# One 128-node span per edge group in the two edge sums, gathers listed without a loop

### Which function is being tuned?

```python
# layer 0: sum of sparse neighbour rows, divided by the degree
msg = h_sparse[src]
summed = segment_sum(msg, dst, num_segments=n)
deg = segment_sum(ones(E), dst, num_segments=n)
neigh = summed / maximum(deg, 1.0)[:, None]

# layer 1: attention over the edges (and a loop at each node)
logits = a_src[src] + a_dst[dst]
logits = where(logits >= 0, logits, 0.2 * logits)
seg_max = segment_max(logits, dst, num_segments=n)
ex = exp(logits - seg_max[dst])
denom = segment_sum(ex, dst, num_segments=n)
alpha = ex / (denom[dst] + 1e-16)
out = segment_sum(alpha[:, :, None] * h[src], dst, num_segments=n)
out = relu(out.reshape(n, HEADS * C) + bias)
```

### What does the change do?

Each group now names 128 consecutive nodes that begin at its first destination, not two aligned blocks. A node's place in the span is its number modulo 128 (so the span is "turned"), and nodes 128 or more beyond the first get a code out of reach of the selector. The selector is half as wide, TensorE makes one product for each tile, and VectorE adds the one result twice, to two neighbouring blocks of the accumulator, each time scaled by a column of 0 and 1 that picks the rows of that block. In layer 0 ScalarE builds the selector. In layer 1 VectorE joins the two blocks of the attention table, and ScalarE writes the exponentials twice, to PSUM for VectorE's product and beside the rows. In all three stages the gathers are listed one by one with indices read straight from `src_i`. The setup gains steps that make the codes; the padding edges go to node N.

```diff
-        def gather_groups(pool, sems_, table, idx, into, width, tiles, groups):
...
-                pool.tensor_copy(idx[half][:, 0:count * tiles],
-                                 src_i[:, bass.ds(g * tiles, count * tiles)]).then_inc(s_ix, 1)
...
+        def gather_groups(pool, s_free, s_arr, table, into, width, tiles, groups):
+            for g in range(groups):
+                s = g % SLOTS3
                 pool.wait_ge(s_free, g + 1)
                 pitch = into[s].shape[1] // tiles
                 for k in range(tiles):
                     pool.indirect_dma_start(
                         into[s][:, k * pitch:k * pitch + width], None, table,
-                        bass.IndirectOffsetOnAxis(ap=at[:, s * tiles + k:s * tiles + k + 1],
+                        bass.IndirectOffsetOnAxis(ap=src_i[:, g * tiles + k:g * tiles + k + 1],
                                                   axis=0)).then_inc(s_arr[s], 16)
...
+                def coded(out, d, far, low, high):      # setup, for rows and for columns
+                    done(dve.tensor_single_scalar(low, d, P - 1, ALU.bitwise_and))
+                    done(dve.tensor_tensor(high, d, low, ALU.subtract))
+                    done(dve.scalar_tensor_tensor(high, high, float(P), far, ALU.add, ALU.mult))
+                    done(dve.tensor_tensor(out, high, low, ALU.add))
...
+        def add_turned(dve, acc, lo, g, width, bank, added):
+            for half in range(2):
+                av = acc[:, bass.ds(lo * width + half * width, width)]
+                dve.scalar_tensor_tensor(av, bank[:, 0:width], turn[half][:, bass.ds(g, 1)], av,
+                                         ALU.mult, ALU.add).then_inc(added, 1)
...  layer 0: VectorE's selector goes, ScalarE's comes
-                    dve.tensor_tensor(S[s][:].rearrange("p (k d) -> p k d", k=GT),
-                                      iota[:].unsqueeze(1).broadcast_to([P, GT, WIN * P]),
-                                      dst_rel[:, cols(g, GT)].unsqueeze(2).broadcast_to([P, GT, WIN * P]),
-                                      ALU.is_equal).then_inc(s_sel, 1)
...
+            @block.scalar
+            def _(act):
+                def select(g, s, i):
+                    act.wait_ge(s_mm, g + 1)
+                    hold(act)
+                    for k in range(GT):
+                        ins = act.activation(S[s][:, k * P:(k + 1) * P], iota[:], ACT.Abs,
+                                             bias=dst_code[:, bass.ds(g * GT + k, 1)], scale=-1.0)
+                    ins.then_inc(s_abs, 1)
+                    act.wait_ge(s_abs, g + 1)
+                    act.activation(S[s][:], S[s][:], ACT.Relu, bias=1.0, scale=-1.0).then_inc(s_sel, 1)
...  both sums, TensorE
-                    for j in range(WIN):
-                        mm = sum_rows(pe, lambda k: S[s][:, k * WIN * P:(k + 1) * WIN * P], G[s], AW, j * P,
-                                      psum[2 * s + j])
-                    mm.then_inc(s_mm, 1)
+                    pe.wait_ge(s_acc, g * 2 + 1)
+                    sum_rows(pe, S[s], G[s], AW, psum[s]).then_inc(s_mm, 1)
...  layer 1, ScalarE
+                    act.activation(weights_of(s), lg[s][:], ACT.Exp).then_inc(s_ex, 1)
                     act.activation(G[s][:].rearrange("p (k w) -> p k w", w=MSG)[:, :, D:MSG],
-                                   lg[s][:].rearrange("p (k h) -> p k h", h=HEADS), ACT.Exp).then_inc(s_ex, 1)
+                                   lg[s][:].rearrange("p (k h) -> p k h", h=HEADS), ACT.Exp).then_inc(s_exg, 1)
...  layer 1, VectorE (weights_of(s) lies in PSUM)
+                    dve.tensor_scalar(AMw[s][:], AM3[:, bass.ds(lo * AP3, AP3)], turn[0][:, bass.ds(g, 1)], None,
+                                      ALU.mult).then_inc(s_amh, 1)
...
+                    dve.tensor_scalar(T[:], drow[s][:], node_id[:, 0:1], None, ALU.is_equal).then_inc(s_T, 1)
+                    dve.wait_ge(s_amh, g + 1)
+                    dve.scalar_tensor_tensor(AMw[s][:], AM3[:, bass.ds(lo * AP3 + AP3, AP3)], turn[1][:, bass.ds(g, 1)],
+                                             AMw[s][:], ALU.mult, ALU.add).then_inc(s_amw, 1)
...
                     hv = Gv[:, :, 0:D].rearrange("p k (h c) -> p k h c", c=C)
-                    wv = Gv[:, :, D:MSG].unsqueeze(3).broadcast_to([P, GT, HEADS, C])
+                    wv = weights_of(s).rearrange("p (k h) -> p k h", h=HEADS).unsqueeze(3).broadcast_to(
+                        [P, GT, HEADS, C])
                     dve.tensor_tensor(hv, hv, wv, ALU.mult).then_inc(s_wt, 1)
```

More of the change, by code:

```diff
@@ L38 @@
 SLOTS3 = 3
-WIN, WIN32 = 2, 3
+WIN32 = 3
 NORM = 5
@@ L134, in program @@
         ident = sb(ctx, "ident", [P, P])
-        iota = sb(ctx, "iota", [P, WIN * P])
+        iota = sb(ctx, "iota", [P, P])
         block_neg = sb(ctx, "block_neg", [P, NT])
@@ L138, in program @@
         src_i = sb(ctx, "src_i", [P, NG * GT], I32)
-        shift = sb(ctx, "shift", [P, 1])
-        dst_rel = sb(ctx, "dst_rel", [P, NG * GT])
-        base = sb(ctx, "base", [P, NG])
+        dst_code = sb(ctx, "dst_code", [P, NG * GT])
+        turn = [sb(ctx, "turn_low", [P, NG]), sb(ctx, "turn_high", [P, NG])]
         base32 = sb(ctx, "base32", [P, MG])
@@ L211, in program @@
             lo_b = [sb(st, "lo_b", [P, NG * 4], I32), sb(st, "lo_b32", [P, MG * 4], I32)]
-            ids = sb(st, "ids", [P, WIN * P], I32)
+            ids = sb(st, "ids", [P, P], I32)
+            base = sb(st, "base", [P, NG])
+            start_in = sb(st, "start_in", [P, NG], I32)
+            low_r = sb(st, "low_r", [NG, GE], I32)
+            far_r = sb(st, "far_r", [NG, GE])
+            high_r = sb(st, "high_r", [NG, GE])
+            low_c = sb(st, "low_c", [P, NG * GT], I32)
+            far_c = sb(st, "far_c", [P, NG * GT])
+            high_c = sb(st, "high_c", [P, NG * GT])
             s_tail = sem(st, "tail_zeroed")
@@ L251, in _ @@
                                         pattern=[[-1, P]], channel_multiplier=1))
-                for dst, step, per_partition in ((iota, 1, 0), (node_id, P, 1), (block_neg, -P, 0)):
+                for dst, step, first_, per_partition in ((iota, 1, 0, 0), (node_id, P, 0, 1), (block_neg, -P, -P, 0)):
                     wide = dst.shape[1]
-                    done(pool.iota(ids[:, 0:wide], pattern=[[step, wide]], base=0, channel_multiplier=per_partition))
+                    done(pool.iota(ids[:, 0:wide], pattern=[[step, wide]], base=first_,
+                                   channel_multiplier=per_partition))
                     done(pool.tensor_copy(dst[:], ids[:, 0:wide]))
@@ L262, in _ @@
                 dve.wait_ge(s_ld, 96)
[L263 to L273, removed]
+                def coded(out, d, far, low, high):
[3 more added lines that the diff above has]
+                    done(dve.tensor_tensor(out, high, low, ALU.add))
@@ new lines, in _ @@
+                r = rng[0]
+                done(dve.tensor_reduce(r[:, 0:1], rows[0][:], AX.X, ALU.min))
+                done(dve.tensor_reduce(r[:, 1:2], rows[0][:], AX.X, ALU.max))
+                done(dve.tensor_copy(r[:, 3:4], r[:, 0:1]))
+                done(dve.tensor_tensor(r[:, 2:3], r[:, 1:2], r[:, 0:1], ALU.subtract))
+                done(dve.tensor_copy(first[0][:], r[:, 0:1]))
+                done(dve.tensor_single_scalar(r[:, 0:3], r[:, 0:3], 7, ALU.arith_shift_right))
+                done(dve.tensor_scalar(r[:, 1:3], r[:, 1:3], 1.0, None, ALU.add))
@@ new lines, in _ @@
+                done(dve.tensor_scalar(far_r[:], rows[0][:], first[0][:], float(P), ALU.subtract, ALU.is_ge))
+                coded(rel[0][:], rows[0][:], far_r[:], low_r[:], high_r[:])
+                r = rng[1]
+                done(dve.tensor_reduce(r[:, 0:1], rows[1][:], AX.X, ALU.min))
+                done(dve.tensor_reduce(r[:, 1:2], rows[1][:], AX.X, ALU.max))
+                done(dve.tensor_single_scalar(r[:, 0:2], r[:, 0:2], 5, ALU.arith_shift_right))
+                done(dve.tensor_scalar(r[:, 1:2], r[:, 1:2], 1.0, None, ALU.add))
@@ L274, in _ @@
+                done(dve.tensor_tensor(r[:, 2:3], r[:, 1:2], r[:, 0:1], ALU.subtract))
+                done(dve.tensor_copy(r[:, 3:4], r[:, 0:1]))
+                done(dve.tensor_scalar(first[1][:], r[:, 0:1], 32.0, None, ALU.mult))
+                done(dve.tensor_scalar(rel[1][:], rows[1][:], first[1][:], None, ALU.subtract))
                 dve.sem_inc(s_rng, 1)
                 dve.wait_ge(s_rld, 64)
-                done(dve.tensor_scalar(base[:], lo_b[0][:].rearrange("p (g f) -> p g f", f=4)[:, :, 0], float(P), None,
-                                       ALU.mult))
+                starts = lo_b[0][:].rearrange("p (g f) -> p g f", f=4)[:, :, 3]
@@ L278, in _ @@
+                dve.wait_ge(s_po, 8)
+                done(dve.tensor_copy(base[:], starts))
+                done(dve.tensor_single_scalar(start_in[:], starts, P - 1, ALU.bitwise_and))
```

(144 more changed lines are left out.)

14 lines of the change are left out of this document (1 added, 13 removed).

### Where does the old version spend its time?

The page is one execution under the profiler, slowest core; times in us unless marked ns, Lnnn a source line. Parts: engine busy times, 40 slices in busy tenths (PEclk is TensorE's granted clock), DMA queues, the critical chain, the costliest instruction groups (busy, mean ns, idle before and its releaser), DMA issues. The chain is left out here.

```text
span 2807.3 us, 35689 instructions
## 1 busy us (share of the span) xinstructions
PE 1670.0 (59%) x8162; PEld 1378.0 (49%) x8163; DVE 1142.9 (41%) x2897; ACT 743.3 (26%) x1619; POOL 1418.2 (51%) x1504
## 2 busy tenths in 40 slices
PE   2537777777634899901443333435777777741995
PEld 1225556555533788701333333324666566541994
DVE  4852222222226333367434343335333344456224
ACT  1100000000014222200344444434444444410342
POOL 0047777777500222161477777757777777720000
PEclk9878888888855999955655555557899889875997
DMA  2023333333280111121211111114444444411001
GB/s 76 30 62 88 88 90 89 89 89 92 60 295 19 50 59 56 53 80 34 55 27 26 26 27 26 28 19 111 111 113 110 110 112 112 112 40 38 0 0 46
DMA packets 126398, 192.81 MB, mean 69 GB/s; under 512 B 37228, under 2 KB 86730, under 8 KB 126368
## 3 DMA queue, kind: packets, MB, share of 16 engines
q0 software_dynamic: 55360, 118.60, 16.7%
q1 hardware_dynamic: 58304, 57.09, 6.6%
q10 hardware_dynamic: 12704, 16.80, 1.7%
HBM read 169.44 MB, written 22.90 MB: 69 GB/s over the span
## 5 line engine op out<-in xcount | busy, mean ns | idle before, releaser
L460 PE MATMUL banks<-G,S 128*128 128x257 f32 (+1 forms) x3136 | 831.4, 430 | 341.0 <-DMA G<-t_neigh,idx 180.7
L460 PEld LDWEIGHTS banks<-G,S 128*128 128x128 f32 x3136 | 671.9, 217 | 486.5 <-issue 325.5
L412 POOL DMA_INDIRECT G<-t_gat,idx x392 | 450.0, 1148 | 130.4 <-issue 115.4
L412 POOL DMA_INDIRECT G<-t_neigh,idx x392 | 442.5, 1129 | 129.0 <-issue 110.3
L412 POOL DMA_INDIRECT GA<-t_as,idx x392 | 370.7, 946 | 136.9 <-issue 109.1
L1292 PE MATMUL banks<-ident,ga_rep 128*128 128x128 f32 x784 | 203.0, 440 | 323.5 <-ACT ga_rep L1267 323.5
L1292 PEld LDWEIGHTS banks<-ident,ga_rep 128*128 128x128 f32 x784 | 174.6, 328 | 352.0 <-DVE macc L1335 207.4
L1310 DVE CUSTOM_DVE_ANT_0 off<-off,banks 128x512 bf16<-128x512 bf16 x294 | 186.6, 684 | 302.4 <-PE banks L1292 302.4
L178 ACT ACTIVATE rstd<-rstd 128x25 f32<-128x25 f32 x6 | 1.4, 225 | 785.2 <-DVE rstd L171 785.2
L525 DVE TENSOR_TENSOR acc<-acc,banks 128x514 f32 x49 | 33.9, 691 | 422.7 <-PE banks L460 422.7
L1275 ACT ACTIVATE off<-drow,id_big 128x512 bf16<-128x512 int16 x294 | 189.1, 706 | 0.0
(11 more groups left out here) (270 smaller groups left out, 2181.9 us busy)
## 6 DMA issues: line engine op xcount, KB each, us to landing
W<-in_L_ffn_w ACTq DMA_DIRECT2D x2, 8192.0 KB, 38.6
drow<-t_rel SPq DMA_DIRECT2D x98, 128.0 KB, 2.9
drowb<-t_rel SPq DMA_DIRECT2D x49, 256.0 KB, 3.4
t_moe<-yout SPq DMA_DIRECT2D x58, 128.0 KB, 1.7
G<-t_neigh,idx POOLq DMA_INDIRECT x392, 2.8
GA<-t_as,idx POOLq DMA_INDIRECT x392, 2.4
G<-t_gat,idx POOLq DMA_INDIRECT x392, 2.8
t_gat<-HL SPq DMA_DIRECT2D x25, 130.0 KB, 2.8
```

The costliest lines, as they stand in the source:

```text
L412: pool.indirect_dma_start(into[s][:, k * pitch:k * pitch + width], None, table, bass.IndirectOffsetOnAxis(ap=at[:, s * tiles + k:s * tiles ...
L460: mm = pe.matmul(bank[:, 0:width], S(k)[:, at:at + P], rows_[:, k * width:(k + 1) * width], start=(k == 0), stop=(k == GT - 1))
```

### What were the times without the change?

| What | Value |
|---|---|
| Time, median of 3 runs | 2812.19 us (2811.11 to 2814.13) |
| Span of the profiled execution, first to last instruction | 2807.3 us |
| TensorE busy, mean granted clock | 1670.0 us (59%), 0.762 |
| VectorE / ScalarE busy | 1142.9 us (41%) / 743.3 us (26%) |
| GpSimd busy | 1418.2 us (51%) |
| GpSimd busy from 500 to 600 us (neighbour sum) | 77.97 us |
| GpSimd busy from 1500 to 1600 us (maximum) | 73.64 us |
| GpSimd busy from 2100 to 2200 us (weighted sum) | 77.96 us |
| TensorE busy and clock in the same three stretches | 71.39 us at 0.85; 39.36 us at 0.50; 70.87 us at 0.93 |

### Faster or slower?

Faster: a run takes 7.2% less time than it did.

The changed kernel takes 2609.42 us (median of 4 runs, 2608.62 to 2611.67) against 2811.65 us: a ratio of 0.928, 95% interval 0.9268 to 0.9296, so 7.2% or 202 us less. The forecast was 2622 us, 2590 to 2690. The profiled execution took 2609.24 us, its span is 2607.6 us.

The account below looks back on a forecast made before the run. The prediction took GpSimd's gathers to bound all three edge stages. From 2812 us it took 151 for shorter gathers and 54 for index copies, and added 15 for setup and short VectorE operations: 2622 us, range 2590 to 2690.

Parts of the forecast that it names:

- GpSimd bounds the edge stages, TensorE does not: All three edge stages: GpSimd issues 1,176 gathers almost back to back; halving TensorE's products saves almost nothing by itself.
- An operand in PSUM frees the gathers: Two edge sums: without long VectorE operations with both inputs in SBUF, gathers return to 946 ns, saving 151 us.
- priced this at 79 us: Layer 1 weighting product: if it still holds gathers up despite PSUM, 79 us come back, time about 2700 us.
- The index copies cost 54 us: GpSimd's index copies: 18 us busy and 56 us of waits go, 20 us of issue gaps stay; 54 us saved.
- The new steps in the setup cost about 10 us: Setup: making the codes adds some ten VectorE steps, estimated at 10 us.
- Short VectorE operations keep some of the delay: Gathers: about 5 us more may be lost to short VectorE operations that stay.
- The way to a slower kernel: Before 1,176 gathers: code fetch grows issue gaps from 0.3 to 0.6 us, 353 us more, about 2975 us; slower: chance 0.04.
- the sum: Whole kernel: 2812 - 151 - 54 + 15, about 2622 us.

### Why was the prediction right?

The main cause of the 202 us is that VectorE no longer holds up GpSimd's gathers. GpSimd sets the pace of all three edge stages, and in the two sums a VectorE operation of 2.29 us with both inputs in SBUF stretched one gather in nearly every group (46 and 48 in the 49 groups of each sum) from 0.95 to between 1.9 and 3.1 us. The change gives one of these operations to ScalarE and one an operand in PSUM. Done alone, on the kernel before, that took 2664.9 us against 2808.2 us, 143 us less; the mean gather of the two sums fell from 1,129 and 1,148 ns to 947 and 963 ns. The other cause is the straight list of gathers without index copies: alone, it took 61 us off. The two add up to 204 us.

Point by point:

- GpSimd bounds the edge stages, TensorE does not. Right. With TensorE's products made twice in the changed kernel, so that it has the work of before, the ratio to the kernel before stayed at 0.928. The new one-block span, the most visible part of the change, gave next to no time by halving the products: some 5 us at the ends of the two sums, after the last gather.
- An operand in PSUM frees the gathers. Right, and this was the uncertain step: it was read from one gather that overlapped an add from PSUM and took 0.94 us. That gather could not show it, because it had begun 0.57 us before the add. In the same stretch of the kernel before, a gather that was under way when a selector build began, with both inputs in SBUF, took 0.95 us as well; only the next one, which began during the build, was stretched:

```profile
515.03 0.95 POOL L412 DMA_INDIRECT G<-t_neigh,idx  x1 [0.30 <-issue]
515.22 2.29 DVE L506 TENSOR_TENSOR S<-iota,dst_rel 128x2048 f32<-128x2048 f32 x1 [0.18 <-issue]
516.28 2.05 POOL L412 DMA_INDIRECT G<-t_neigh,idx  x1 [0.30 <-issue]
```

So on that one row the step was luck. The trace before did hold the evidence: 24 gathers of the neighbour sum began during an add from PSUM, and all took 0.94 to 0.95 us. What proves it for the product is a run. With the weights of the product put back into SBUF, and nothing else changed but the wait for them, the time rose from 2609 to 2682 us and the mean gather of the weighted sum from 959 to 1,144 ns, at the same 2.29 us for the product. The prediction priced this at 79 us; it was 73 us, or 76 us by the ratios to the kernel before.

- The index copies cost 54 us. Right in kind: with the straight list alone the kernel before took 2747.2 us, 61 us less, of which 5 us were shorter gathers in the two sums.
- The new steps in the setup cost about 10 us. The layer norm behind the setup began 8.3 us later (41.8 against 33.5 us), the first gather 7.7 us later.
- Short VectorE operations keep some of the delay, about 5 us. Right: the gathers at 949 and 959 ns, against 946 ns, make 392 x (0.003 + 0.013) = 6 us.
- The way to a slower kernel, that a straight list of 1,176 gathers must be fetched as code and doubles the gaps, did not come about: the gap was 0.305 us on average, as before.

What the sum left out is most of why the time came out 13 us under it: outside the way from first to last gather, and past the setup, the span lost another 9 us, most of it after the last gather of each of the two sums: from there to the next layer norm 27.9 us became 24.6 us, and 49.0 us became 45.8 us. The sum treated the stages as if they ended with their last gather. Behind it TensorE's last group is waited for, and with half the products it fell from 8.91 to 5.28 us and from 10.18 to 6.61 us; with the products made twice, 2.0 and 3.3 us of this came back.

The Trainium skill, in the page "SBUF — State Buffer", section "Who interferes with whom", says that a VectorE instruction with two SBUF inputs contends with a GpSimd instruction that reads SBUF, and that one with at most one SBUF input, outside the two-port modes, does not. The traces agree: a gather, which reads its indices from SBUF, took 2.66 us when it began during the product with both inputs in SBUF, and 0.95 us during the one with an input in PSUM. The same section reports a probe in which a tensor_tensor did not stall a DMA, and gives as an inferred reason that descriptor generation needs the write interface of the port pair that VectorE and GpSimd share. For the gathers of this kernel the outcome of that probe does not hold: a tensor_tensor with both inputs in SBUF did hold them up. Which interface they wait for no run here shows, nor whether the comparison that makes T, with one wide input, ran in a two-port mode when it held gathers up to 1.21 us.

### What carries over to other kernels?

Where GpSimd issues gathers back to back, look at the mean length of one beside its median: 1,129 against 946 ns said that a few were held up, and the timeline showed by which operation. Judge an operation by the gathers that begin during it; one already under way says nothing. Such an operation need not become shorter: moving it to ScalarE, or one of its inputs to PSUM, was enough here. A change that halves the work of an engine that waits for transfers can be right and still have its whole gain elsewhere; making that work twice tells it in one run.

### What did the runs show of the hardware?

When TensorE's products were made twice, its granted clock rose with the work. In the neighbour sum (200 to 300 us) it was 0.71 with 61 us of TensorE busy, and 0.93 with 78 us when each product was made twice, both means between the two levels of 1.2 and 2.4 GHz; in the maximum stage, with 41 us busy, it stood at 0.50, the lower level. So the halved products ran at a lower mean clock, and the last group of the neighbour sum took 5.28 us at 0.70 against 7.20 us at 1.00 with double the products. How far the higher clock was needed for the doubled products to fit was not tested; as an estimate, the last group of the weighted sum took 6.61 us at 0.56, after TensorE had been idle for 7.1 us, and twice that would be more than the 10.0 us (8 x 1.25 us) that GpSimd takes for the gathers of a group.

A gather that began during a 2.29 us VectorE operation with both inputs in SBUF ended 0.82 us (median) after that operation's end, nearly a whole gather of 0.95 us, and the sooner it began the longer it stood: 2.66 us beside a product that began 0.46 us earlier. One that was already under way was not held: in the two sums of the kernel before, 69 gathers were under way when such an operation began, by up to 0.95 us, and the longest took 0.97 us. So in these traces the operation stops a gather near its start or not at all, and what it costs is about what is left of it when a gather begins.
